# One-tile first units, an interleaved fold, an earlier low half of W1, and seven identity products

### What does this kernel compute?

```python
def _cin_layer(x0, xk, W, b):
    out = jnp.einsum('bhd,bmd,shm->bsd', xk, x0, W) + b[None, :, None]
    return jax.nn.relu(out)

e = stack of 39 table rows of 16 numbers for each batch row        # (512, 39, 16)
x1 = _cin_layer(e, e, W1, b1)                                      # (512, 128, 16)
x2 = _cin_layer(e, x1, W2, b2)                                     # (512, 128, 16)
z = jnp.concatenate([x1.sum(axis=-1), x2.sum(axis=-1)], axis=-1)
h = jnp.concatenate([z, dense_ctx], axis=1)                        # (512, 272)
h = jnp.maximum(h @ W_top1 + b_top1, 0.0)                          # 512 units
h = jnp.maximum(h @ W_top2 + b_top2, 0.0)                          # 256 units
y = h @ W_top3
```

### What does the change do?

Layer 1 works on five units instead of four: tile 0 alone, tile 1 alone, then three of two tiles. `w1_lo` is computed before tile 0's rows are placed; the lows of W2's first chunk move from GpSimd to VectorE; VectorE places the rows of tiles 1 and 2 and multiplies tile 1's pairs before it takes tile 0's low parts; W2's chunks 2 to 4 are loaded after tile 1's rows. The sums and the total of a tile lie interleaved (`[P, S, 6]`), so the fold reads neighbours; the last two accumulations of VectorE and GpSimd's total write there with a stride. In the last tile GpSimd adds the two halves of its total, which leaves two blocks instead of four, so `sum_last` has 3 + 2 + 2 = 7 products. The early head products of the last bank are split around `sum_last`. The owners of the banks and all tables of slots are new.

```diff
@@ -40,9 +40,9 @@
...
 TILES_IN_GROUP = 4
-TILES_IN_UNIT = 2
-UNIT_ROWS = TILES_IN_UNIT * TILE_ROWS
-UNIT_COLS = TILES_IN_UNIT * P
+MAX_UNIT = 2
+UNIT_COLS = MAX_UNIT * P
+UNITS = [range(0, 1), range(1, 2), range(2, 4), range(4, 6), range(6, 8)]
@@ -71,46 +71,46 @@
...
 BANK = FIELDS_IN_BANK * S
-OWNERS = ["VVVSVSSSSV", "SSVVSSVVVS", "SVSSVSVSSV", "SVVSVSSVSS", "SSSVSSVVVS", "VVSVVSSSSV", "SSVVVVSSSV", "VVSSVVSSVS"]
+OWNERS = ["VVSVVVSSSS", "VVSVSSSVVS", "VSSVSSVSVV", "SSSSVVSSVV", "VSVSSSVSSV", "SVSSVSVVSS", "VVSSSVSVSV", "SSVVSVSVVS"]
 LAST_IN_FOLD = 1
...
 W2_CHUNKS = BANKS // W2_CHUNK_BANKS
-HELD_FROM = 1
-POOL_FIRST = [("rows", 0), ("rows", 1), ("rows", 2), ("products", 1), ("w2", 0), ("rows", 3),
+W2_AFTER = {1: 0, 2: 1}
+POOL_FIRST = [("rows", 0), ("rows", 1), ("rows", 2), ("rows", 3),
               ("w2", 3), ("w2", 4), ("rows", 4)]
-W2_LOW_AT = {1: 0, 2: 0}
-W2_HIGH_AT = {3: 1, 4: 1}
+W2_LOW_AT = {0: -2, 1: 0, 2: 0}
+W2_HIGH_AT = {0: -2, 1: -2, 2: -1, 3: 0, 4: 3}
...
 TOTAL = slice(V_SUMS, V_SUMS + FIELDS_IN_BANK)
-LAST_BANKS = slice(TOTAL.stop, TOTAL.stop + LAST_IN_FOLD * FIELDS_IN_BANK)
-BEFORE = -1
-PREPARED_AT = {2: {"x0": [-1], "product": [-1], "turn": [0, 2], "high": [1, 3], "low": [0, 0]}, 3: {"x0": [1], "product": [1], "turn": [7, 13], "high": [7, 10], "low": [3, 10]}, 4: {"x0": [8], "product": [16], "turn": [17, 21], "high": [19, 22], "low": [17, 19]}, 5: {"x0": [19], "product": [23], "turn": [26, 30], "high": [27, 29], "low": [26, 29]}, 6: {"x0": [30], "product": [34], "turn": [36, 41], "high": [36, 39], "low": [36, 43]}, 7: {"x0": [40], "product": [43], "turn": [43, 48], "high": [42, 48], "low": [44, 50]}}
-LAYER1_AT = {1: [9, 14, 15, 16, 16], 2: [31, 31, 34, 35, 36], 3: [47, 50, 51, 51, 54]}
-X1_AT = {1: 17, 2: 38, 3: 51}
-X1_LO_AT = {1: 16, 2: 37, 3: 56}
-X1_COPY_AT = {1: 22, 2: 38, 3: 59}
-P1_AT = [8, 46, 57, 62]
-FOLD_AT = [17, 26, 35, 50, 54, 69, 75]
-RELU_AT = [20, 35, 40, 53, 69, 73, 79]
-SUM_AT = [25, 41, 46, 69, 73, 77, 79]
-H1_AT = 78
+LAST_TOTAL = 2
+BEFORE, SPLIT = -1, -2
+PREPARED_AT = {1: {"x0": [-2], "product": [-2], "turn": [-1, 1], "high": [0, 1], "low": [0, 0]}, 2: {"x0": [-2], "product": [-1], "turn": [5, 7], "high": [6, 7], "low": [4, 5]}, 3: {"x0": [3], "product": [6], "turn": [12, 14], "high": [10, 12], "low": [6, 11]}, 4: {"x0": [8], "product": [14], "turn": [21, 24], "high": [20, 24], "low": [19, 24]}, 5: {"x0": [24], "product": [25], "turn": [27, 29], "high": [27, 30], "low": [26, 29]}, 6: {"x0": [32], "product": [32], "turn": [36, 41], "high": [34, 40], "low": [36, 40]}, 7: {"x0": [38], "product": [41], "turn": [47, 49], "high": [45, 47], "low": [42, 48]}}
+LAYER1_AT = {1: [3, 4], 2: [15, 15, 15], 3: [33, 34, 35], 4: [52, 56, 57]}
+X1_AT = {1: 5, 2: 13, 3: 35, 4: 54}
+X1_LO_AT = {1: 2, 2: 16, 3: 38, 4: 57}
+X1_COPY_AT = {0: 0, 1: 7, 2: 24, 3: 38, 4: 61}
+P1_AT = [9, 31, 44, 53, 69]
+FOLD_AT = [18, 33, 40, 43, 58, 69, 74]
+RELU_AT = [26, 43, 45, 59, 61, 70, 75]
+SUM_AT = [28, 48, 50, 64, 72, 77, 78]
+H1_AT = 79
+H1_FIRST, H1_AFTER = [2], [3]
 WARM_UP, WARM_ON, WARM_L1 = 39, 6, 3
-WARM_SUM, WARM_H1, WARM_H2 = 3, 2, 2
+WARM_SUM, WARM_H1, WARM_H2 = 1, 1, 2
...
@@ -331,9 +346,9 @@
...
             for c in range(W2_CHUNKS):
-                if c == HELD_FROM:
-                    sp.wait_ge(rows_in[0], 16 * BLOCK_ROWS)
+                if c in W2_AFTER:
+                    sp.wait_ge(rows_in[W2_AFTER[c]], 16 * BLOCK_ROWS)
                 sp.dma_start(w2_f[:, w2_cols(c)], w2_t[:, w2_cols(c)]).then_inc(w2_in[c], 16)
@@ -375,9 +390,6 @@
...
                     gather_tile(n)
-                elif step == "products":
-                    pool.wait_ge(product_done, (n + 1) * PRODUCTS)
                 else:
...
@@ -399,10 +412,13 @@
...
                             add(pool_sum[:, 0], bank[:, 0] if n == 1 else pool_sum[:, 0], bank[:, n])
+                        elif LAST_TOTAL == FIELDS_IN_BANK:
+                            add(last_total[:].rearrange("p a s -> p (a s)"), pool_sum[:, 0], bank[:, n])
                         else:
-                            pool.wait_ge(fold_step, t - 1)
-                            add(total, pool_sum[:, 0], bank[:, n])
+                            add(pool_sum[:, 1], pool_sum[:, 0], bank[:, n])
+                    if LAST_TOTAL < FIELDS_IN_BANK:
+                        pool.wait_ge(pool_step, step + added - 1)
+                        add(last_total[:], halves[1][:, 0:LAST_TOTAL], halves[1][:, LAST_TOTAL:2 * LAST_TOTAL])
                     continue
@@ -418,7 +434,7 @@
...
                 after(pool, fold_step, t - 1)
-                add(total, pool_sum[:, 0], pool_sum[:, 1])
+                add(total, halves[0], halves[1])
                 gathered_first = sum(step == "rows" for step, _ in POOL_FIRST)
...
@@ -508,6 +529,8 @@
...
+                    if o == "V" and n < RING[o]:
+                        pe.wait_ge(pair_lo_done, n + 1)
                     if n >= RING[o]:
@@ -523,37 +546,35 @@
...
-            def h1_early(half):
+            def h1_early(i):
                 pe.wait_ge(top_in, 16 * TOP_DMAS)
-                pe.wait_ge(p1_done, UNITS)
-                if half == 0:
+                pe.wait_ge(p1_done, len(UNITS))
+                if i < T1 // 2:
...
                     pe.wait_ge(acc_done, accs_by(v_banks - RING["V"]))
-                for i in range(half * T1 // 2, (half + 1) * T1 // 2):
-                    units = slice(i * P, (i + 1) * P)
-                    nc.tensor.matmul(h1_block(i), wt1[:, 0, units], p1_t[:], start=(i % (T1 // 2) == 0), stop=False,
-                                     skip_group_check=True)
-                    nc.tensor.matmul(h1_block(i), wt1_ctx[:, units], ctx_sb[:], start=False, stop=False,
-                                     skip_group_check=True)
+                units = slice(i * P, (i + 1) * P)
+                nc.tensor.matmul(h1_block(i), wt1[:, 0, units], p1_t[:], start=(i % (T1 // 2) == 0), stop=False,
+                                 skip_group_check=True)
+                nc.tensor.matmul(h1_block(i), wt1_ctx[:, units], ctx_sb[:], start=False, stop=False,
+                                 skip_group_check=True)
...
-                every = sums[LAST % 2]
-                accs = [every[:, i, :] for i in range(V_SUMS)]
-                total = [every[:, i, :] for i in range(TOTAL.start, TOTAL.stop)]
-                ends = [every[:, i, :] for i in range(LAST_BANKS.start, LAST_BANKS.stop - SHORT)]
-                blocks = ends + accs + total
+                ends = [last_ends[:, i, :] for i in range(FIELDS_IN_BANK - SHORT)]
+                own = [accs[LAST % 2][:, i, :] for i in range(V_SUMS)]
+                total = [last_total[:, i, :] for i in range(LAST_TOTAL)]
+                blocks = ends + own + total
                 pe.wait_ge(p2_done, 1)
...
                         pe.wait_ge(acc_done, accs_until(TILES))
-                    if i == len(ends) + len(accs):
+                    if i == len(ends) + len(own):
@@ -575,8 +596,8 @@
...
             warm_up(WARM_ON)
-            turn(1, 0)
-            turn(1, 1)
+            for t, piece in pieces_for("turn", SPLIT):
+                turn(t, piece)
             warm_up(WARM_L1)
@@ -587,8 +608,11 @@
...
-            h1_early(1)
+            for i in H1_FIRST:
+                h1_early(i)
             sum_last()
+            for i in H1_AFTER:
+                h1_early(i)
...
@@ -692,14 +717,11 @@
...
             nc.scalar.activation(w1_hi[:], w1_sum[:], ACT.Copy).then_inc(w1_hi_done, 1)
-            split_w2(0)
+            prepare(SPLIT)
             pairs_high(0, 0)
             pairs_high(0, 1)
-            pairs_high(1, 0)
-            pairs_high(1, 1)
-            split_w2(1)
             x1_high(0)
-            split_w2(2)
+            prepare(BEFORE)
             for t in range(TILES):
@@ -778,23 +800,22 @@
...
                 dve.wait_ge(x1_hi_done, u + 1)
-                nc.vector.scalar_tensor_tensor(out=x1_lo[u % 2][:], in0=x1_bank[:, 0:UNIT_COLS], scalar=0.0,
-                                               in1=x1_hi[u % 2][:].bitcast(F32), op0=ALU.max, op1=ALU.subtract
+                nc.vector.scalar_tensor_tensor(out=x1_lo[:, unit_cols(u)], in0=x1_bank[:, 0:width_of(u)], scalar=0.0,
+                                               in1=x1_hi[:, unit_cols(u)].bitcast(F32), op0=ALU.max, op1=ALU.subtract
                                                ).then_inc(x1_lo_done, 1)
...
                 dve.wait_ge(x1_done, u + 1)
-                nc.vector.tensor_reduce(p1_t[:, u * UNIT_ROWS:(u + 1) * UNIT_ROWS],
-                                        x1[u % 2][:].rearrange("h (b d) -> h b d", d=D), AX.X, ALU.add
-                                        ).then_inc(p1_done, 1)
+                rows = slice(UNITS[u].start * TILE_ROWS, UNITS[u].stop * TILE_ROWS)
+                nc.vector.tensor_reduce(p1_t[:, rows], x1[u % 2][:, 0:width_of(u)].rearrange("h (b d) -> h b d", d=D),
```

(87 more changed lines are left out.)

8 lines of the change are left out of this document (4 added, 4 removed).

### What did one profiled run look like?

The page is one execution under the profiler, slowest core; times in us unless marked ns, Lnnn a source line. Parts: engine busy times, 40 slices in busy tenths (PEclk is TensorE's granted clock), DMA queues, the critical chain, the costliest instruction groups (busy, mean ns, idle before and its releaser), DMA issues.

```text
span 107.8 us, 1696 instructions; the slowest of 8 cores (106.2 to 107.8 us)
## 1 busy us (share of the span) xinstructions
PE 96.7 (90%) x503; PEld 78.7 (73%) x503; DVE 80.3 (74%) x232; ACT 64.9 (60%) x212; POOL 70.6 (65%) x52
## 2 busy tenths in 40 slices
PE   4999688684698999996999998999999999999993
PEld 3788456553486788874898876889868888888891
DVE  3004559995998597999999995699998999784111
ACT  4003336187479397599754989974299796773120
POOL 0477728808987998998798385785805949984000
DMA  1796269800000000000000129000000000000000
GB/s 26 107 262 183 8 192 246 348 5 0 0 12 6 3 3 3 3 0 3 9 0 0 6 83 324 0 0 6 0 6 0 0 0 0 0 0 6 0 0 0
DMA packets 3389, 4.99 MB, mean 46 GB/s; under 512 B 1123, under 2 KB 2211, under 8 KB 3380
## 3 DMA queue, kind: packets, MB, share of 16 engines
q1 hardware_dynamic: 2740, 4.72, 15.0%
q0 software_dynamic: 640, 0.17, 2.3%
HBM read 4.88 MB, written 0.00 MB: 45 GB/s over the span
## 4 chain that ended last, share of the span: by engine, by line
PE 48%; POOL 12%; DVE 12%; ACT 10%; DMA 9%; issue 6%; DVEq 0%; ACTq 0%
POOL gathered L363 8%; ACT scaled L684 7%; DMA gathered<-table,row_idx 6%; PE y_banks_S L516 6%; PE y_banks_V L516 5%; PE y_banks_S L517 5%; PE y_banks_S L521 5%; PE y_banks_V L517 5%; PE y_banks_V L521 5%; PE x_bank L466 5%; POOL w_lo L291 4%; DVE sums L841 3%; DVE pair_lo L769 3%; DMA idx_in<-idx 3%; PE turn_bank L436 2%
## 5 line engine op out<-in xcount | busy, mean ns | idle before, releaser
L684 ACT ACTIVATE scaled<-y_banks_S,x 128x128 f32<-128x128 f32 x168 | 46.5, 427 | 10.9 <-PE y_banks_S L521 9.9
L841 DVE SCALAR_TENSOR_TENSOR sums<-y_banks_V,x,sums 128x128 f32<-128x128 f32 x125 | 34.5, 342 | 1.3 <-PE y_banks_V L521 1.2
L363 POOL DMA_INDIRECT gathered<-table,row_idx x20 | 21.2, 1058 | 5.3 <-issue 4.3
L387 POOL TENSOR_TENSOR pool_sum<-scaled 128x1024 f32<-128x1024 f32 (+1 forms) x8 | 18.1, 2261 | 8.8 <-ACT scaled L684 8.6
L516 PE MATMUL y_banks_S<-w_hi,x_hi 128*128 128x512 f32 (+1 forms) x43 | 17.8, 413 | 0.6 <-ACT scaled L684 0.6
L517 PE MATMUL y_banks_S<-w_lo,x_hi 128*128 128x512 f32 (+1 forms) x43 | 16.9, 394 | 0.0
L521 PE MATMUL y_banks_S<-w_hi,x_lo 128*128 128x512 f32 (+1 forms) x43 | 16.9, 393 | 0.0
L387 POOL TENSOR_TENSOR pool_sum<-pool_sum,scaled 128x512 f32<-128x512 f32 (+1 forms) x8 | 13.7, 1708 | 3.9 <-ACT scaled L684 3.2
L516 PE MATMUL y_banks_V<-w_hi,x_hi 128*128 128x512 f32 (+1 forms) x37 | 15.2, 412 | 0.9 <-DVE sums L841 0.9
L570 PE MATMUL x_bank<-warm 128*128 128x512 f32 x48 | 13.3, 435 | 1.5 <-DVE warm L845 1.5
L517 PE MATMUL y_banks_V<-w_lo,x_hi 128*128 128x512 f32 (+1 forms) x37 | 14.2, 384 | 0.0
(11 more groups left out here) (75 smaller groups left out, 129.8 us busy)
## 6 DMA issues: line engine op xcount, KB each, us to landing
w_f<-w_t SPq DMA_DIRECT2D x4, 512.0 KB, 7.8
wt<-w_top SPq DMA_DIRECT2D x2, 512.0 KB
w_sum<-w_a SPq DMA_DIRECT2D x1, 448.0 KB, 5.5
w_other<-w_b SPq DMA_DIRECT2D x1, 448.0 KB, 6.4
w_f<-w_t SPq DMA_DIRECT2D x1, 448.0 KB, 7.6
gathered<-table,row_idx POOLq DMA_INDIRECT x20, 2.9
ident_f<-ident SPq DMA_DIRECT2D x1, 64.0 KB, 2.7
b_rows<-b SPq DMA_DIRECT2D x1, 64.0 KB, 7.0
```

What stands on the lines that cost most here:

```text
L363: nc.gpsimd.indirect_dma_start(out=gathered[:, n, :], out_offset=None, in_=table, in_offset=bass.IndirectOffsetOnAxis(ap=row_idx[:, n:n + ...
L387: nc.gpsimd.tensor_tensor(to, one, other, ALU.add).then_inc(pool_step, 1)
L684: last = nc.scalar.activation(to[:, f * S:(f + 1) * S], y_bank["S"][n % RING["S"]][:, f * S:(f + 1) * S], ACT.Copy, scale=x0[:, t, first + ...
L841: nc.vector.scalar_tensor_tensor(out=acc, in0=y, scalar=x, in1=b2_rows[:] if start else acc, op0=ALU.mult, op1=ALU.add).then_inc(acc_done, 1)
```

### How fast was the old version?

| | |
|---|---|
| time, median of 3 | 109.53 us (109.35 to 109.89) |
| the profiled execution's own time | 109.61 us |
| its span on the slowest core | 107.8 us (cores 106.2 to 107.8) |
| TensorE matmuls busy | 96.7 us, 90% |
| VectorE busy | 80.3 us, 74% |
| GpSimd busy | 70.6 us, 65% |
| ScalarE busy | 64.9 us, 60% |
| seven folds on VectorE (`x_sum<-sums`) | 10.8 us, 1538 ns each |
| chain that ended last, by engine | PE 48%, GpSimd 12%, VectorE 12%, ScalarE 10%, DMA 9%, issue 6% |

### What did the forecast say?

TensorE was to set the pace from layer 2 on; before it, gathers, VectorE's products and splits, and layer 1. Gains of 1.4 + 0.3 + 0.8 = 2.5 us, kept as 2.3, gave 107.2 us, range 105.5 to 109.2 us.

### What happened to the run time?

The edit cost 4.1% of the run time.

The changed kernel takes 114.39 us, the median of four executions (113.48 to 116.0), against 109.5 us before: 1.041 of the time, 95% interval 1.032 to 1.051. It is slower. The profiled execution took 113.83 us; its slowest core, core 1, has a span of 112.0 us, where the slowest core before had 107.8 us.

The account below looks back on a forecast made before the run.

Parts of the forecast that it names:

- Start, a lead of 1.4 us: Ahead of layer 2: it starts at about 21.4 us, its fifth bank 2.3 us sooner; less 0.9 us for transposes.
- Middle, 0.3 us gained: TensorE's two stretches of 10 us: of 1.7 idle us, the contiguous fold, relieving VectorE, may save 0.3 us.
- Tail, 0.8 us gained: End of kernel: seven identity products, not nine, save 0.5 us; moved head products up to 0.4 us, less a wait.
- The extra layer-1 work of one-tile units: Layer 1 on TensorE: extra loads, carried to the end only in the slower case; no size of its own.
- The way to the other side: Slower case: VectorE's longer queue eats the lead, TensorE carries extra loads and GpSimd's wait to 110.3 us; slower 0.09.

### Why was the prediction wrong?

The main cause of the slower time is the order of the work ahead of layer 2, above all that VectorE now waits for the table rows of tile 2 before it computes the low parts of tile 0's products, without which layer 1 of tile 0 cannot end. On the slowest core those rows were placed at 19.90 us and layer 2 started at 24.73 us, 1.93 us later than in the kernel before. TensorE, idle twice ahead of it, had fallen to its lower clock, which made the first tile of layer 2 1.7 us longer: 3.6 us together. The second cause is that VectorE's products for tile 3 met GpSimd's adds, some 2 us. The tail gave 1.27 us back, and the span of the slowest core grew by 4.2 us.

The runs bear this out so far. With only the two orders of the start put into the kernel before (VectorE's rows of tile 2 and ScalarE's high part of W2's second chunk, each ahead of tile 0's parts), its time rose from 110.26 to 114.11 us (ratio 1.036, 1.027 to 1.045). There it was all late start, 3.9 us of it, without the meeting and with no loss behind the start, so this run shows what the orders cost, and not how the loss of the changed kernel is made up. The changed kernel took 114.39 us. With GpSimd made to wait for tile 3's products it took 112.18 us, with both orders of the start put right only 113.86 us, and with both repairs 110.55 us: 3.8 of the 4.9 us won back. Putting the start right is thus worth 1.6 us once the meeting is gone, less than the 3.6 us that it cost the slowest core. That repair moved tile 2's products into another meeting with GpSimd (2.45 instead of 1.04 us), and three cores were still late for another reason, told below; the share of each is not measured.

Point by point:

- *Start, a lead of 1.4 us: this step failed.* The prediction put layer 2 at 21.4 us. On the slowest core it came at 24.73 us, 3.3 us later. It knew of VectorE's wait for tile 2's rows, but had them at about 17.3 us, by adding 2.3 us to the landing of tile 1's. They were placed at 19.90 us on that core, 2.6 us later; between the rows and layer 2 it then took 4.83 us, against 4.08 us on a core at the full clock. W2's chunks are on their way at that time, and the DMA engines were 84% busy from 12 to 17 us and 67% from 17 to 22 us; that they delay the rows is not shown. Where the rows did come in time, the step held: with GpSimd made to wait and nothing else touched, one core had them at 17.08 us and started layer 2 at 21.16 us and its fifth bank at 26.54 us, against 21.4 and 26.3 us forecast.
- *ScalarE's part of the start: overlooked, and not what set it.* ScalarE's high part of W2's second chunk now stands ahead of tile 0's, which it took at 17.95 us on the slowest core (before: 13.84 us). It held TensorE idle for 2.75 us, but the last wait ahead of it there was for TensorE's own signal that it has transposed tile 0's products, recorded at 17.92 us, and layer 2 followed tile 2's rows at 4.74 to 4.83 us on seven of eight cores, however early the high parts were.
- *The clock: not in the sum.* The prediction priced every pass after the start at the full clock. On the slowest core the granted clock was 0.50 from 18.8 to 29.0 us, where before it was 1.00 throughout. The first tile of layer 2 took 12.38 us instead of 10.68 us at the full clock: 1.7 us. The Trainium skill, page TensorE: Matmul & The Clock Gate, section "What's actually happening", calls the throttled state the default that activity releases; the drop at 18.8 us, behind TensorE's idle stretch of 2.75 us, agrees.
- *Middle, 0.3 us gained: wrong in sign.* The fold went from 1538 to 943 ns, as meant, but tile 3's products on VectorE met GpSimd's adds on six of eight cores and took 3.25 + 1.26 us instead of 1.04 + 0.19 us; TensorE idled 2.33 us for it. With GpSimd made to wait for these products, nothing else touched, the changed kernel fell from 114.39 to 112.18 us. Without the meeting no gain shows either: with both repairs, the cores at the full clock needed 62.7 us from the first bank of tile 1 to the last bank, the cores before 62.6 us.
- *Tail, 0.8 us gained: right, and too small.* From the last bank to the end it was 9.59 instead of 10.86 us, 1.27 us gained. The identity products took 1.81 us, against 1.77 us forecast; the moved head products, which let them start 0.61 us sooner, were priced at 0.4 us at most. GpSimd's extra step did fit in, at 0.72 us.
- *The extra layer-1 work of one-tile units: right that it is paid for.* With GpSimd made to wait, the core at the full clock needed 74.06 us from the start of layer 2 to the last bank, with a whole layer 1 more in it, where the cores before needed 74.1 to 74.5 us.
- *The way to the other side* was named rightly in its first half (the longer queue ahead of tile 0's low parts), but priced at 110.3 us, since it lacked the clock and the meeting, and blamed GpSimd's step, which cost nothing.

With both repairs the cores at the full clock had spans of 103.9 to 105.0 us, their median 2.7 us under that of the kernel before (107.05 us). That this is near the 2.3 us forecast is luck: it is made of a start 3.3 us sooner, a middle 1.8 us longer and a tail 1.3 us shorter, and of another order of work. The time did not follow, as on three cores ScalarE still took tile 0's high parts some 3 us late, and the time is that of the slowest of eight. The trace shows what it waited for, TensorE's signals of its transposes, recorded at 17.2 to 17.8 us there and by 14.4 us on the others, but not why they were late. With W2's load held back three of eight cores still had a late signal. That stays open, and so does the share of each of the two orders, as no run undid one of them by itself.

### What carries over to other kernels?

Work put ahead of the first critical step of an in-order engine also puts its DMA wait there. A landing that is read from another trace is good only for the traffic of that trace, so ask of each moved step what it waits for on the unluckiest core. When TensorE is warmed up on purpose, an idle stretch behind the warm-up costs twice, its own length and then the lower clock. Where VectorE's two-input products meet GpSimd's adds, order them with a wait: 0.5 us of GpSimd's patience bought 2.2 us here. And look where a repair puts the work it moves: tile 2's products, taken out of the start, met GpSimd again. When the view of a wait names no source, look up the semaphore's own record before blaming the engine that waits.

### What was unexpected of the hardware?

- The same products took 1.04 or 3.25 us by a difference of 0.1 us: on core 0 they had begun 0.69 us ahead of GpSimd's add (35.33 and 36.02 us), on core 1 only 0.59 us (37.96 and 38.55 us), and there the second of their instructions came too late.
- Tile 2's rows were placed between 15.39 and 19.90 us on the cores of one execution, with the same program.
- TensorE's counts of tile 0's transposes stand in the trace some 4 us after the transposes' end in the profile (17.97 and 13.88 us on the slowest core), on some cores and not on others, in the changed kernel and all five of its variants. The engine that waits for them looks late.
- A reduction of six values with neighbours in memory took 943 ns, over a stride of 512 bytes 1538 ns, and GpSimd's strided total was hardly slower for it (1306 against 1291 ns).
